# Linear attention: the router's transposes, products and searches moved later in three engines' orders, the last rows normalised by VectorE

## The chip, the core and the metric

The kernel runs on one core of one Trainium2 chip. The metric is the device time of one execution in microseconds, the median over the runs. TensorE does the matrix products and transposes, VectorE (DVE) the elementwise work and searches, ScalarE (ACT) activations and copies, GpSimd (POOL) powers and indirect DMAs; SyncE (SP) issues the other DMAs. A granted TensorE clock of 1.0 is 2.4 GHz and 0.5 is 1.2 GHz.

## The reference, cut to what matters

The program is four blocks of gated cross-attention and feed-forward over x, 2048 rows of 128. The change lies in the third block: its cross-attention is linear, and the feed-forward behind it is a mixture of 8 experts with the best 2 for each row. The router reads the layer-normalised output of the attention.

```python
x = x + tanh(g_xattn[2]) * L2_xattn(layernorm(x), ctx, ...)
#   u = silu(xn @ Wg.T + bg);  v = ctx @ Wv.T + bv
#   q = relu(xn @ Wq.T + bq) ** 2;  k = relu(ctx @ Wk.T + bk) ** 2
#   kv = k.T @ v;  z = q @ sum(k) + EPS;  out = (u * (q @ kv) / z) @ Wo.T + bo
x = x + tanh(g_ffn[2]) * L2_ffn(layernorm(x), ...)
#   probs = softmax(xn @ w_router);  topk_w, topk_idx = top_k(probs, 2)
```

## The kernel before

`linear_attention` (L864) is one stage of the program. Its 2048 rows are 16 tiles of 128, taken as four groups of four tiles. The weights and work buffers stay in SBUF. Each engine has one order written out by hand, and semaphores (`upto`, `wait_ge`) tie the orders together; there is no scheduler. An engine that waits at one instruction holds all that is behind it in its order.

At the start TensorE and VectorE make keys, values and their products from the context for all four groups (`project_context`, `sum_context`, `keys_and_values`). Meanwhile GpSimd gathers the rows of the block before (`fetch_pairs`, L148: two indirect DMAs for each tile, at most four tiles ahead), and VectorE adds them to x (`join`, called by `take`, L926; two additions and one bn_stats a tile). When four tiles are joined, VectorE works out their statistics and GpSimd the scale and offset (`scale_of_group`, L173).

Then TensorE goes through i = 0 to 4. For group i it does the transposes of the normalised rows (L1151, into bank X), the products Q (L1155) and U (L1157), four pairs of products A (L1162) and Z (L1169). One iteration later it does O of that group (L1142). ScalarE normalises the rows (xn, L1057), copies the transposes (L1063), squares q (L1069) and takes silu of U (L1072). VectorE makes qr from Q (L1011), the product ua from A and silu (L1017), and in `finish` (L950) adds the bias rows (L963) and O (L970) to x and takes statistics of the new rows. GpSimd makes their scale and offset (`scale_of_rows`, L901).

The router works on these new rows, group by group: `normal_rows` (L1030, ScalarE, L1039) writes them normalised into rn; SP stores them to DRAM (L894) for the gather of the next stage; `turn_rows` (L1116, TensorE, L1122) transposes them into bank R; `take_rows` (L1043, ScalarE, L1048) copies R into the one buffer rT; `choose` (L1125, TensorE, eight products at L1132) makes the logits in bank L; `rank` (L981, VectorE) copies them (L985, this counts lg_read) and searches the best (L989, L993). `choose(g)` waits for rT of g and for lg_read of g - 1; `turn_rows(g)` waits for the rows of g and for the copy of g - 1. `take_two` (L1175) ends the stage on VectorE; `dispatch` (L1292) follows, and its first steps are VectorE's.

Before the change TensorE does `choose(i - 2)` at the head of iteration i, ahead of O, and `turn_rows(i - 1)` at its end. ScalarE does `take_rows(g - 2)` ahead of a group's normalising, and `normal_rows(g - 1)` last. VectorE does `rank(i - 2)` last in iteration i. The last group's rows are normalised by ScalarE between two copies. On the last group ScalarE also loads a table (L1074, recorded at L90) ahead of `normal_rows`.

Of the kernel before, what the change touches and what calls it, by code (L numbers as in the profile page):

```python
# [10 lines left out]
ACT, ALU = mybir.ActivationFunctionType, mybir.AluOpType  # L11
# [28 lines left out]
def upto(engine, sem, tile, per=1):  # L40

    if isinstance(tile, int) and tile < 0:
        return
    engine.wait_ge(sem, (tile + 1) * per)
# [43 lines left out]
def load_table(nc, m, func):  # L88

    nc.scalar.activation(m.primed[:], m.ln_alpha[:], func)  # L90
# [773 lines left out]
def linear_attention(nc, m, wg, wv, wo, wq, wk, bg, bv, bk, bq, bo, fetch, wr):  # L864
# [18 lines left out]
    with sems(nc, "l2_", *names) as s, nc.Block() as block:  # L883
# [41 lines left out]
        def _(dve):  # L925
# [55 lines left out]
            def rank(g):  # L981
                if not there(g):
                    return
                upto(dve, s.lg_done, g)
                nc.vector.tensor_copy(m.lg[:, group(g), :], L[:, g * G * E:(g + 1) * G * E].rearrange("p (t e) -> p t e", e=E))\  # L985
                    .then_inc(s.lg_read, 1)
                upto(dve, s.lg_read, g)
                for v in range(g * G, (g + 1) * G):
                    out = nc.vector.max(m.tops[:, v, :], m.lg[:, v, :])  # L989
                out.then_inc(s.top_done, 1)  # L990
                upto(dve, s.top_done, g)
                for v in range(g * G, (g + 1) * G):
                    out = nc.vector.max_index(m.idxs[:, v, :], m.tops[:, v, :], m.lg[:, v, :])  # L993
                out.then_inc(s.idx_done, 1)
# [8 lines left out]
            for i in range(GROUPS + 1):  # L1003
                take(i + 1, 0)
                finish(i - 1)
                take(i + 1, 1)
                take(i + 1, 2)
                if there(i):
                    upto(dve, s.q_done, i)
                    upto(dve, s.qq_ready, i - 1, 2)  # L1010
                    nc.vector.tensor_scalar(m.qr[:], Q, bq, 0.0, ALU.add, ALU.max).then_inc(s.qr_ready, 1)  # L1011
                take(i + 1, 3)
                if there(i):
                    upto(dve, s.a_done, i)
                    upto(dve, s.us_ready, i)
                    upto(dve, s.out_done, i - 1)
                    nc.vector.tensor_tensor(ua[:], A[:], us[i % 2], ALU.mult).then_inc(s.ua_ready, 1)  # L1017
                rank(i - 2)
            rank(GROUPS - 1)
            take_two(nc, dve, m, s, GROUPS)  # L1020

        @block.scalar
        def _(act):
            load_table(nc, m, ACT.Silu)
            for g in range(GROUPS):
                upto(act, s.kv_done, g)
                nc.scalar.copy(kvs[g], KV).then_inc(s.kvs_ready, 1)
            act.wait_ge(s.cleared, 2)

            def normal_rows(g):  # L1030
                if not there(g):
                    return
                upto(act, s.row_nmr_ready, g)
                upto(act, s.rT_done, g - 2)
                if g >= 2:
                    act.wait_ge(stored[g % 2], g // 2 * 16)
                for t in range(G):
                    u = g * G + t
                    out = nc.scalar.activation(rn[g % 2][:, t * D:(t + 1) * D], m.x[:, u, :], ACT.Identity,  # L1039
                                               scale=m.rstd[:, u:u + 1], bias=m.nmr[:, u:u + 1])  # L1040
                out.then_inc(s.rn_ready, 1)

            def take_rows(g):  # L1043
                if not there(g):
                    return
                upto(act, s.rT_done, g)
                upto(act, s.lg_done, g - 1)
                nc.scalar.copy(rT, R).then_inc(s.rT_ready, 1)  # L1048

            for g in range(GROUPS):  # L1050
                q = g % 2
                take_rows(g - 2)
                upto(act, s.nmr_ready, g)
                upto(act, s.xT_done, g - 2)
                for t in range(G):
                    u = g * G + t
                    out = nc.scalar.activation(xn[q][:, t * D:(t + 1) * D], m.x[:, u, :], ACT.Identity,  # L1057
                                               scale=m.rstd[:, u:u + 1], bias=m.nmr[:, u:u + 1])
                out.then_inc(s.xn_ready, 1)
                upto(act, s.xT_done, g)  # L1060
                upto(act, s.q_done, g - 2)
                upto(act, s.u_done, g - 2)
                nc.scalar.copy(xnT[q], X[:]).then_inc(s.xnT_ready, 1)  # L1063
                upto(act, s.qr_ready, g)
                upto(act, s.a_done, g - 2)
                upto(act, s.z_done, g - 2)
                for b in range(2):
                    own = lambda tensor: tiles(tensor[:])[64 * b:64 * b + 64, :, S * b:S * b + S]
                    nc.scalar.activation(own(qq[q]), own(m.qr), ACT.Square).then_inc(s.qq_ready, 1)  # L1069
                upto(act, s.u_done, g)  # L1070
                upto(act, s.ua_ready, g - 2)
                nc.scalar.activation(us[q], U, ACT.Silu, bias=bg).then_inc(s.us_ready, 1)  # L1072
                if g == GROUPS - 1:
                    load_table(nc, m, ACT.Exp)  # L1074
                normal_rows(g - 1)
            take_rows(GROUPS - 2)
            normal_rows(GROUPS - 1)
            take_rows(GROUPS - 1)

        @block.tensor  # L1080
        def _(pe):
# [34 lines left out]
            def turn_rows(g):  # L1116
                if not there(g):
                    return
                upto(pe, s.rn_ready, g)
                upto(pe, s.rT_ready, g - 1)  # L1120
                for t in range(G):
                    out = nc.tensor.transpose(R[:, t * P:(t + 1) * P], rn[g % 2][:, t * P:(t + 1) * P], m.ident)  # L1122
                out.then_inc(s.rT_done, 1)

            def choose(g):  # L1125
                if not there(g):
                    return
                upto(pe, s.rT_ready, g)
                upto(pe, s.lg_read, g - 1)
                for t in range(G):  # L1130
                    u = g * G + t
                    out = nc.tensor.matmul(L[:, u * E:(u + 1) * E], rT[:, t * P:(t + 1) * P], wr, start=True, stop=True)  # L1132
                out.then_inc(s.lg_done, 1)

            for i in range(GROUPS + 1):
                g = i - 1
                choose(i - 2)
                if there(g):
                    upto(pe, s.ua_ready, g)
                    upto(pe, s.o_added, g - 1)  # L1140
                    for t in range(G):
                        out = nc.tensor.matmul(O[:, t * D:(t + 1) * D], ua[:, t * P:(t + 1) * P], wo, start=True, stop=True)  # L1142
                    out.then_inc(s.out_done, 1)
                if not there(i):
                    turn_rows(g)
                    continue
                p = i % 2
                upto(pe, s.xn_ready, i)
                upto(pe, s.xnT_ready, i - 1)
                for t in range(G):  # L1150
                    out = nc.tensor.transpose(X[:, t * P:(t + 1) * P], xn[p][:, t * P:(t + 1) * P], m.ident)  # L1151
                out.then_inc(s.xT_done, 1)
                upto(pe, s.xnT_ready, i)
                upto(pe, s.qr_ready, i - 1)
                nc.tensor.matmul(Q, wq, xnT[p], start=True, stop=True).then_inc(s.q_done, 1)  # L1155
                upto(pe, s.us_ready, i - 1)
                nc.tensor.matmul(U, wg, xnT[p], start=True, stop=True).then_inc(s.u_done, 1)  # L1157
                upto(pe, s.kvs_ready, i)
                upto(pe, s.qq_ready, i, 2)
                upto(pe, s.ua_ready, i - 1)  # L1160
                for t in range(G):
                    out = nc.tensor.matmul(A[:, t * P:(t + 1) * P], kvs[i][:, t * D:(t + 1) * D], qq[p][:, t * P:(t + 1) * P],  # L1162
                                           start=True, stop=True)
                out.then_inc(s.a_done, 1)
                if i:
                    pe.wait_ge(s.wz_chain, 3 * (i - 1) + 1)
                for t in range(G):
                    u = i * G + t
                    out = nc.tensor.matmul(ZQ[:, u:u + 1], qq[p][:, t * P:(t + 1) * P], m.ks_all[:, u:u + 1], start=True, stop=True)  # L1169
                out.then_inc(s.z_done, 1)  # L1170
                turn_rows(g)
            choose(GROUPS - 1)


def take_two(nc, dve, m, s, groups):  # L1175
# [850 lines left out]
```

## Time and profile before

| | |
|---|---|
| median of 3 runs | 796.75 us (796.67 to 801.61) |
| profiled execution | 803.01 us |
| its span, first to last instruction | 801.3 us |
| mean granted TensorE clock | 0.803 |
| TensorE (PE) busy | 553.0 us, 69% of the span |
| VectorE busy | 516.3 us, 64% |
| ScalarE busy | 365.4 us, 46% |
| GpSimd busy | 352.5 us, 44% |

The rows further down come from the profiled execution; their times count from the start of its span. An instruction's row has its start, its duration, engine, line, operation, what it writes and reads, how many are merged in the row, and in brackets the idle time of the engine before it with what ended it. The loop over i runs from 396.9 us to about 463.

### The profile page before, as it was taken

What the parts mean: (1) busy time and instruction counts of PE and PEld (TensorE: products, weight loads), DVE (VectorE), ACT (ScalarE), POOL (GpSimd) and SP (SyncE); (2) the same over time, 40 slices, a digit from 0 to 9 for tenths busy, and PEclk for the clock granted to TensorE, in tenths of its full rate; (3) what the DMA queues carried; (4) which work ended last, traced back from release to release, by engine and by line L of the source; (5) the groups of instructions that cost most, each with busy time, mean ns of one, the idle gap of its engine ahead of it and who ended that gap; (6) DMA issues with size and microseconds to landing.
All of it is one profiled execution on the core that took longest, in us unless ns stands there. A gap on an engine that the chain in (4) does not pass through costs nothing. (4 is left out here: it accounts for less than half of the span.)

```text
span 801.3 us, 17107 instructions
## 1 busy us (share of the span) xinstructions
PE 553.0 (69%) x5762; PEld 457.0 (57%) x5762; DVE 516.3 (64%) x1614; ACT 365.4 (46%) x968; POOL 352.5 (44%) x473
## 2 busy tenths in 40 slices
PE   0789981139999739998577539996268897972640
PEld 0467761116787629998545429996157674552540
DVE  4189985874877555554586465664568885677464
ACT  0468842715665214343233315765247772740550
POOL 2257762225453165554583155554886331004440
PEclk9789995558998559998876558999569998985895
DMA  7000000866000002225321002222110000000116
GB/s 237 0 2 2 3 2 0 311 218 211 5 19 22 14 15 67 69 71 148 144 59 28 26 10 58 74 70 52 43 35 25 2 2 27 14 14 0 32 36 157
DMA packets 41110, 46.57 MB, mean 58 GB/s; under 512 B 6144, under 2 KB 33408, under 8 KB 40256
## 3 DMA queue, kind: packets, MB, share of 16 engines
q1 hardware_dynamic: 34912, 33.74, 13.1%
q0 software_dynamic: 5248, 10.76, 6.2%
q8 instruction: 48, 0.79, 0.4%
q10 hardware_dynamic: 864, 0.97, 0.4%
q14 instruction: 38, 0.31, 0.1%
HBM read 32.87 MB, written 12.32 MB: 56 GB/s over the span
## 5 line engine op out<-in xcount | busy, mean ns | idle before, releaser
L1522 POOL DMA_INDIRECT xg<-XN,tok x80 | 83.6, 1044 | 68.7 <-PE bankA L1636 52.1
L1630 PE MATMUL S<-xgT,w 128*128 128x128 f32 x688 | 96.7, 286 | 2.1 <-ACT xgT L1590 2.1
L1622 PE MATMUL PT<-w,probs 128*128 128x128 f32 x640 | 85.9, 278 | 9.6 <-issue 5.1
L1630 PEld LDWEIGHTS S<-xgT,w 128*128 128x128 f32 x688 | 88.4, 201 | 4.2 <-ACT xgT L1590 4.2
L371 POOL TENSOR_TENSOR kexp<-kT,consts 128x512 f32<-128x512 f32 x48 | 49.9, 1039 | 87.2 <-ACT qT L507 87.2
L1622 PEld LDWEIGHTS PT<-w,probs 128*128 128x128 f32 x640 | 78.6, 193 | 11.4 <-issue 11.4
L251 DVE TENSOR_REDUCE rowmax<-S 128x16 f32<-128x1024 f32 x48 | 58.5, 1218 | 34.3 <-PE S L583 34.1
L152 POOL DMA_INDIRECT ctx<-YB,desti x64 | 61.5, 961 | 32.9 <-issue 14.6
L1590 ACT COPY xgT<-bankA 128x128 f32<-128x128 f32 x89 | 23.7, 266 | 97.4 <-PE bankA L1636 97.4
L498 ACT ACTIVATE probs<-probs 128x1024 f32<-128x1024 f32 x48 | 50.8, 1059 | 35.9 <-DVE probs L266 30.3
L598 PE MATMUL PT<-consts,probs 128*128 128x128 f32 x384 | 58.1, 300 | 8.3 <-ACT probs L498 7.9
L598 PEld LDWEIGHTS PT<-consts,probs 128*128 128x128 f32 x384 | 45.8, 152 | 29.0 <-ACT probs L498 21.6
L651 PEld LDWEIGHTS PT<-vexp,PTs 128*64 128x64 f32 x1536 | 54.3, 145 | 4.8 <-issue 4.8
L651 PE MATMUL PT<-vexp,PTs 128*64 128x18 f32 x1536 | 54.8, 215 | 2.2 <-DVE PTs L275 1.5
L1601 ACT ACTIVATE probs<-S,b 128x128 f32<-128x128 f32 x192 | 55.0, 376 | 0.0
L583 PE MATMUL S<-kexp,qT 32*64 32x256 f32 x768 | 36.3, 437 | 14.6 <-POOL kexp L371 12.1
L1548 DVE COPY w<-WA 128x512 f32 x50 | 21.4, 427 | 37.5 <-PE S L1630 31.2
L266 DVE TENSOR_TENSOR probs<-S,rowmax 128x1024 f32<-128x1024 f32 x32 | 39.2, 1224 | 1.1
L1636 PE MATMUL bankA<-consts,xg 128*128 128x128 f32 x89 | 25.8, 289 | 18.2 <-DMA xg<-XN,tok 16.3
L1548 DVE COPY w<-WB 128x512 f32 x39 | 16.9, 434 | 31.7 <-PE S L1630 29.1
L638 PE MATMUL bankB<-wts,ctxT 128*64 128x128 f32 x384 | 35.7, 313 | 0.0
L618 PE MATMUL bankA<-consts,xn 128*128 128x128 f32 x48 | 15.3, 319 | 24.9 <-ACT xn L527 17.8
(323 smaller groups left out, 1344.6 us busy)
## 6 DMA issues: line engine op xcount, KB each, us to landing
YB<-ys SPq DMA_DIRECT2D x72, 64.0 KB
WA<-in_moe SPq DMA_DIRECT2D x1, 4096.0 KB, 17.0
WB<-in_moe SPq DMA_DIRECT2D x16, 256.0 KB, 5.4
WA<-in_moe SPq DMA_DIRECT2D x4, 1024.0 KB
YS<-xg SPq DMA_DIRECT2D x1, 2048.0 KB, 23.3
XN<-probs SPq DMA_DIRECT2D x6, 256.0 KB, 2.3
xg<-XN,tok POOLq DMA_INDIRECT x80, 3.3
ctxT<-in_ctxT SPq DMA_DIRECT2D x1, 1024.0 KB, 14.0
```

The source lines that it names most:

```text
L152: nc.gpsimd.indirect_dma_start(m.yk[t % 4][k], None, m.YB, bass.IndirectOffsetOnAxis(ap=m.desti[:, k, t:t + 1], axis=0))\
L251: nc.vector.tensor_reduce(mx(u), scores, AX_X, ALU.max).then_inc(s.max_done, 1)
L266: nc.vector.tensor_tensor(pr, scores, rows, ALU.subtract).then_inc(s.sub_done, 1)
L371: nc.gpsimd.tensor_tensor(m.kexp[u % 2][:, 0:HQ, :], m.kT[u % 2][:].unsqueeze(1).to_broadcast([P, HQ, P]), m.head_mask.unsqueeze(2).to_bro ...
L498: nc.scalar.activation(pr, pr, ACT.Exp, scale=scale).then_inc(s.exp_done, 1)
L598: out = nc.tensor.transpose(m.PT[:, cc * P:(cc + 1) * P], m.probs[t % 2][:, cc * P:(cc + 1) * P], m.ident)
L651: out = nc.tensor.matmul(m.PT[64 * b:64 * b + 64, cc * VW:(cc + 1) * VW], turned, m.vexp[t % 4][:, b, cc * VW:(cc + 1) * VW], start=True, ...
L1522: nc.gpsimd.indirect_dma_start(m.xg[u % R][:], None, m.XN, bass.IndirectOffsetOnAxis(ap=m.tok[:, u:u + 1], axis=0))\
L1548: nc.vector.tensor_copy(m.w1[q][:], W[:, 0, bass.ds(e1 * F, F)]).then_inc(s.w1_ready, 1)
L1601: out = nc.scalar.activation((z if selu else hT)[q][:, c * P:(c + 1) * P], H_[q][:, c * P:(c + 1) * P], ACT.Identity if selu else func[lay ...
L1622: out = nc.tensor.matmul(Y[p][:, 0:D], hT[p][:, k * P:(k + 1) * P], m.w2[p][:, k * D:(k + 1) * D], start=(k == 0), stop=(k == FC - 1))
L1630: out = nc.tensor.matmul(H_[q][:, k * P:(k + 1) * P], m.w1[q][:, k * P:(k + 1) * P], m.xgT[q][:], start=True, stop=True)
```

## The change

In TensorE's order `choose(i - 2)` moves from the head of an iteration to its end, behind Z. `turn_rows` moves from the end of an iteration to the next one, between U and A. `turn_rows` and `choose` of the last two groups follow the last O. In ScalarE's order `take_rows(g - 2)` moves from ahead of the group's normalising to behind its silu (and, for the last group, behind the table load), just ahead of `normal_rows(g - 1)`. In VectorE's order each `rank` moves one iteration later, and `rank(2)` stands behind the loop; behind it VectorE normalises the rows of the last group itself (four tensor_scalar operations), and `rank(3)` follows. ScalarE no longer normalises that group.

```diff
@@ vector
-                rank(i - 2)
+                rank(i - 3)
+            rank(GROUPS - 2)
+            g = GROUPS - 1
+            upto(dve, s.row_nmr_ready, g)
+            upto(dve, s.rT_done, g - 2)
+            dve.wait_ge(stored[g % 2], g // 2 * 16)
+            for t in range(G):
+                u = g * G + t
+                out = nc.vector.tensor_scalar(rn[g % 2][:, t * D:(t + 1) * D], m.x[:, u, :], m.rstd[:, u:u + 1],
+                                              m.nmr[:, u:u + 1], ALU.mult, ALU.add)
+            out.then_inc(s.rn_ready, 1)
             rank(GROUPS - 1)
             take_two(nc, dve, m, s, GROUPS)
@@ scalar
             for g in range(GROUPS):
                 q = g % 2
-                take_rows(g - 2)
                 upto(act, s.nmr_ready, g)
...
                 if g == GROUPS - 1:
                     load_table(nc, m, ACT.Exp)
+                take_rows(g - 2)
                 normal_rows(g - 1)
             take_rows(GROUPS - 2)
-            normal_rows(GROUPS - 1)
             take_rows(GROUPS - 1)
@@ tensor
             for i in range(GROUPS + 1):
                 g = i - 1
-                choose(i - 2)
                 if there(g):
...
                     out.then_inc(s.out_done, 1)
                 if not there(i):
-                    turn_rows(g)
                     continue
...
                 nc.tensor.matmul(U, wg, xnT[p], start=True, stop=True).then_inc(s.u_done, 1)
+                turn_rows(i - 2)
                 upto(pe, s.kvs_ready, i)
...
                 out.then_inc(s.z_done, 1)
+                choose(i - 2)
+            for g in range(GROUPS - 2, GROUPS):
                 turn_rows(g)
-            choose(GROUPS - 1)
+                choose(g)
```

## Rows read from the trace of the kernel before

**Rows 1.** Waits, 396.9 to 463.2 us: who waits, for whom, total, times, longest.
```profile
DVE x L970 <- PE PT L1142: 8.6, 3, 3.3
```

**Rows 2.** Timeline: ua, choose and O, then the next two O.
```profile
416.75 0.68 DVE L1017 TENSOR_TENSOR w<-PT,kexp 128x512 f32<-128x512 f32 x1
...
419.47 1.87 PE L1132 MATMUL S<-router_w,mask 128*128 128x8 f32 x8 [0.68 <-ACT mask L1048]
...
421.19 2.05 PE L1142 MATMUL PT<-wts,w 128*128 128x128 f32 x8
...
435.69 2.05 PE L1142 MATMUL PT<-wts,w 128*128 128x128 f32 x8
...
449.65 2.06 PE L1142 MATMUL PT<-wts,w 128*128 128x128 f32 x8
```

**Rows 3.** Timeline: group 2's normalising and transposes, and the last gather.
```profile
420.89 1.65 ACT L1057 ACTIVATE kexp<-x,nmr,rstd 128x128 f32<-128x128 f32 x4 [1.48 <-POOL nmr L179]
...
423.04 1.06 PE L1151 MATMUL bankA<-consts,kexp 128*128 128x128 f32 x4
...
424.85 0.94 POOL L152 DMA_INDIRECT ctx<-YB,desti  x1 [0.30 <-issue]
```

**Rows 4.** Windows: stretch, length, busy time by engine, granted clock, DMA.
```profile
431.80:445.90 14.10, 12.61 (x46) 9.14 (x46) 6.91 (x39) 6.64 (x14) 1.60 (x4) 0.53 0.08 21
```

**Rows 5.** Timeline: the stage's own steps in groups 2 and 3.
```profile
419.93 1.13 DVE L963 SCALAR_TENSOR_TENSOR x<-rows,qgate,x 128x128 f32<-128x128 f32 x4
...
428.25 0.73 DVE L1011 TENSOR_SCALAR qr<-S,cols 128x512 f32<-128x512 f32 x1
...
429.98 1.13 PE L1162 MATMUL PT<-w,ctx 128*128 128x128 f32 x8 [3.21 <-issue]
...
430.94 1.16 PE L1169 MATMUL bankB<-ks_all,w 128*128 128x1 f32 x8
...
439.28 2.07 PE L1155 MATMUL S<-probs,wts 128*128 128x512 f32 x2 [0.67 <-ACT probs L1063]
...
443.13 2.05 PE L1162 MATMUL PT<-w,mask 128*128 128x128 f32 x8
...
443.80 1.28 ACT L90 ACT_TABLE_LOAD   x1
```

**Rows 6.** Windows of 1 us: the granted clock (PEclk) as it changes.
```profile
404.00:405.00 1.00, 0.89 (x7) 0.70 (x7) 0.87 (x6) 0.87 (x2) 0.69 (x2) 0.89 0.12 25
...
431.00:432.00 1.00, 1.00 (x9) 1.00 (x8) 0.82 (x3) 1.00 (x3) 1.00 (x1) 0.76 0.00 0
...
445.00:446.00 1.00, 1.00 (x9) 0.94 (x8) 0.79 (x2) 0.99 (x5) 0.00 (x0) 0.91 0.00 0
```

**Rows 7.** Timeline: rows of group 1, nmr and xn of group 3.
```profile
430.49 1.63 ACT L1039 ACTIVATE probs<-x,nmr,rstd 128x128 f32<-128x128 f32 x4
...
432.07 0.20 POOL L179 TENSOR_TENSOR nmr<-mean,rstd 128x4 f32<-128x4 f32 x1
...
433.81 1.65 ACT L1057 ACTIVATE kexp<-x,nmr,rstd 128x128 f32<-128x128 f32 x4
```

**Rows 8.** Timeline: the tail, from rank(2) to the last rank.
```profile
454.77 0.18 DVE L985 COPY lg<-S 128x32 f32<-128x32 f32 x1
...
455.88 0.16 DVE L993 FIND_INDEX8 idxs<-tops,lg 128x8 uint32<-128x8 f32 x1
...
456.18 1.65 ACT L1039 ACTIVATE probs<-x,nmr,rstd 128x128 f32<-128x128 f32 x4 [8.01 <-POOL nmr L908]
...
457.88 1.12 PE L1122 MATMUL S<-consts,probs 128*128 128x128 f32 x4 [6.18 <-ACT probs L1039]
...
459.68 1.88 PE L1132 MATMUL S<-router_w,mask 128*128 128x8 f32 x8 [0.68 <-ACT mask L1048]
461.59 0.19 DVE L985 COPY lg<-S 128x32 f32<-128x32 f32 x1 [5.55 <-PE S L1132]
```

**Rows 9.** Timeline of a later stage: VectorE normalising eight tiles.
```profile
675.90 2.14 DVE L1212 TENSOR_SCALAR probs<-x,rstd,nmr 128x128 f32<-128x128 f32 x8 [2.77 <-PEq L227]
```

## Prediction

> **What bounds the kernel now.** The chain of waits on the page covers only 3% of the span and never reaches this stage, so it says nothing here. I read in this order: the waits of the stretch 396.9 to 463.2 us, then the timeline of that stretch engine by engine, then its windows with the granted clock. I write "group n" for the loop's groups 0 to 3, and T, Q, U, A, Z, O for TensorE's own work on a group (transposes at L1151, then L1155, L1157, L1162, L1169, L1142); turn, choose, take, rank and normal are the router's functions.
>
> The waits show VectorE idle for 8.6 us in three pieces until an O has ended [rows 1]. The timeline shows why. VectorE's product ua for group 1 ends at 416.75 + 0.68 = 417.43, and O needs nothing more, yet O runs at 421.19, right behind choose(0), which waited for ScalarE's copy of turn(0) [rows 2]. The same stands at O of group 2 (435.69) and of group 3 (449.65) [rows 2]. So the router's small products sit in front of the main chain three times.
>
> Not all of this is on the path. For group 2, ScalarE's normalising (420.89, 1.65 us) waited for GpSimd's nmr, and GpSimd issues gathers until 424.85 + 0.95 [rows 3]. T of group 2 could therefore start at 422.54 at the earliest and did at 423.04 [rows 3]. From group 3 on, TensorE is the bound: in 431.8 to 445.9 it is busy 12.61 of 14.10 us at a granted clock of 0.53, and GpSimd is nearly idle [rows 4].
>
> **The change part by part, walked in times of the profiled execution.** Nothing differs before 417.4, since for groups 0 and 1 each engine keeps its order until turn(0).
>
> *O of group 1 before the router.* It starts at 417.5, not at 421.19. This is 3.7 us early, but T still waits for xn: 422.54 + 0.06 = 422.6, a gain of 0.4 us on TensorE. VectorE gains more: its additions for group 1 can follow the bias additions, which end at 419.93 + 1.13 = 421.06, and the qr that stands behind them at 428.25 comes free some 2.2 us earlier, at 426.1 [rows 5]. T of group 2 takes 1.06 [rows 3] and ScalarE's copy 0.68 up to the next product (457.88 + 1.12 to 459.68 [rows 8]), so Q starts at 424.35. Q at the half clock takes 2.07, and Q with U 3.85 (439.28 to 443.13) [rows 5]. qr then starts at 426.45, bound by Q and no longer by VectorE, and U ends at 428.2.
>
> *turn(0) between U and A.* From qr to A is 429.98 - 428.25 = 1.73 [rows 5], so A could run at 428.2, just when U ends. Now turn(0) comes first: 1.12 at the half clock [rows 8], some 0.6 at the full one (an estimate, the same row at twice the clock). I take 0.9: A at 429.1, a gain of 0.9.
>
> *choose(0) between Z and O.* A and Z take 432.10 - 429.98 = 2.1 at the full clock [rows 5], so choose(0) starts at 431.2. It holds O for 421.19 - 419.47 = 1.72 at the half clock [rows 2], about half of that at the full one. The trace lets the full clock end at 431.8 in this step [rows 6], so I take 1.72: O of group 2 at 432.95, where it was 435.69. The gain is 2.75. So choose is not out of O's way. It has only stopped waiting for ScalarE and has moved from behind ua to beside it (ua ends at about 431).
>
> *xn of group 3.* It ran at 433.81, behind take(1) [rows 7]. Now ahead of it stand take(0) and normal(1), which end at 429.1 + 0.9 + 1.65 = 431.7, and GpSimd's nmr, at 432.27 if nothing moved there [rows 7]. xn ends at 434.0 at the latest, before O does: T follows O's start by 1.85 (423.04 - 421.19) and so starts at 434.8. The whole gain of 2.75 reaches T, and Q starts at 436.55.
>
> *Group 3.* VectorE's additions and statistics for group 2 start with the end of O at 432.95 + 2.06 = 435.0 and take 3.06 (454.77 less the end of the last O, 449.65 + 2.06 [rows 2, 8]), to 438.1; qr waits for Q until 436.55 + 2.07 = 438.65 in any case. From qr to A, 1.73 would give 440.4; U ends at 436.55 + 3.85 = 440.4; then turn(1) at the half clock: A at 441.5, where it was 443.13. A and Z take 2.1 at the full clock; A alone takes 2.05 at the half clock [rows 5], both some 3.9 (an estimate, twice the row of Z and A less their overlap). In before the full clock came back at about 445.1 [rows 6], inside Z; I take 2.6. choose(1) starts at 444.1. It also waits for the copy of rank(0), which VectorE now does behind ua (444.1 as well), and for take(1) behind the table load, which ends 1.95 after U (443.80 + 1.28 less 443.13 [rows 5]): 442.35, and 0.7 for the copy, 443.05. O of group 3: 444.1 + 1.72 = 445.85, where it was 449.65. The gain is 3.8. rank(0) has moved behind ua of group 3: with its 1.27 [rows 8] and the bias additions (1.13, [rows 5]) VectorE is free at about 447.1, and O ends at 447.9, so that move is covered by 0.8; under a fast clock it would not be. normal(1) and normal(2) and their stores come 0.5 to 2 us earlier and nothing waits for them.
>
> *The tail, which gives some back.* Before, the additions, statistics and so on of group 3 bring VectorE free 5.12 us after O (449.65 to 454.77). Then rank(2) runs beside GpSimd's power, normal(3) starts on ScalarE at 456.18, and the last rank at 461.59: 6.82 from 454.77 [rows 8]. In the new order rank(1) stands at 454.77's place, and choose(2) waits for its copy (lg_read), because the logits share a bank; turn(2) and its copy, from 447.9 to about 449.7, are done by then. So: rank(1)'s copy at 450.97, choose(2) at 451.2, 1.91 to its end (459.68 to 461.59), rank(2) from 453.15 for 1.27 (454.77 to 455.88 + 0.16) [rows 8]. normal(3) now queues behind rank(2) on VectorE: not at 452.4, when nmr is there (456.18 - 454.77 = 1.41 on), but at 454.45. Four of its operations take 1.11 (8 of the same form take 2.14 at L1212, [rows 9]: 0.34 + 3 x 0.257), where ScalarE took 1.65. Then turn(3) to the last rank, 457.88 to 461.59 = 3.71: the last rank at 459.3. From 450.97 that is 8.3 instead of 6.8, so the tail is 1.5 longer: 2.05 of queueing and waiting more, 0.54 less for normal. The DMA of the last rows starts at 455.5, over 4 us before the stage ends, and is covered; SP's queue holds nothing else by then.
>
> Sum: 3.8 - 1.5 = 2.3 us less, 461.59 to 459.3. What follows is one chain of VectorE on the ranked values, so the stage's end moves the program's end by as much. The profiled execution (801.3 span, 803.01 its own time) would come to 800.7; it lies 6.3 above the median of before, and a difference taken inside it is set against the median: 796.75 - 2.3 = 794.4.
>
> *A rule beside the rows.* In the rows the granted clock rose to full at the end of U in the first group (0.89 in 404 to 405), after half clock through T, Q and U, but in group 3 only 2 us after U [rows 6]. The Trainium skill (TensorE: Matmul & The Clock Gate, Part 1) says that the half rate is the default and that activity releases the throttle. This speaks against the change: before, turn, choose, O and T of group 2 follow each other almost without a gap and Q runs at the full clock, while in the new order TensorE stands idle from about 419.5 to 422.6. By the rule alone the sum would be rival two; by the row of the first group it is the sum above.
>
> **The rivals.** One: the full clock is granted from the end of the second U on. Then turn(0) costs 0.6 and each choose 0.9. O of group 2 runs at 431.8, T waits for xn until 434.0, Q and U take 2.1 instead of 3.85, A of group 3 waits for qq until 438.3, choose(1) for the table load and take(1) until 440.8, and O comes at 441.7, 7.9 earlier. With the tail's 1.5 that is 6.4 less: 790.3. For it: turn, A, Z, choose and O of a group now follow one another with hardly a gap. Against: in group 3 the mean clock was 0.53 though TensorE was busy for 12.6 of 14.1 us [rows 4].
>
> Two, the slower side: the clock stays at half from 418 on. Place: A and Z of groups 2 and 3, each 3.9 instead of 2.1, with turn and choose now on either side of them. A of group 2 at 429.35, O at 435.0, A of group 3 at 443.55, O at 449.2: 0.45 earlier, and the tail's 1.5 makes it 1.0 slower: 797.8. It decides from the point where the O of group 3 starts later than 448.2. For it: the new gap before T. Against: A of the first three groups took 1.13 in before (one of them in [rows 5]).
>
> Three: the change acts as forecast, but the executions take the other level seen in before. Its runs lie at 796.67, 796.75 and 801.61 with one program, a step of 4.9, so 794.4 + 4.9 = 799.3. For it: the profiled execution lies there too. Against: two of three runs do not.
>
> **How the numbers follow.** The forecast has 0.52, with its own range 792.5 to 796.5 (choose and turn at either clock); rival one 0.13, rival two 0.2, rival three 0.15. The predicted time is 794.4. The range reaches to 790.5, leaving out half of rival one and what lies below, and to 799.0, leaving out half of rival three: 790.5 to 799.0. About 1% (8 us) is what a measurement of this kernel tells from no change. Even rival one stays inside that, so faster by over 1% gets 0.03, slower by over 1% gets 0.02, and within 1% gets 0.95.
>
> **What would show it.** In the changed profile O of group 1 starts at about 417.5 while T of group 2 stays within 0.5 us of 422.6; VectorE's 8.6 us of waiting for O shrinks but does not vanish, since choose still stands ahead; the O of group 3 starts 3 to 4.5 us earlier; choose(2) starts only behind the copy of rank(1); VectorE's normal(3) starts right behind rank(2), and 8.3 us lie from the end of the last statistics to the last rank. The forecast is wrong if choose runs before ua ends, if the last O gains under 2 us, or if the stage ends over 5 us earlier.

## The result, and the profile after

The changed kernel takes 789.27 us (median of 20 runs, 785.27 to 795.26), the kernel before 796.58 us over 20 runs (789.79 to 801.61). The ratio is 0.9918, with a 95% interval of 0.9900 to 0.9937: by it 6.5 us less, 5.0 to 8.0 (the two medians differ by 7.3). The forecast was 794.4, with a range down to 790.5. So the sign was right and the size was not: the gain is nearly three times the 2.3 us of the sum. The rival with the full clock had 790.3.

The profiled execution of the changed kernel has a span of 785.0 us (786.98 its own time). Its stage begins 8.76 us earlier than in before (the first normalising at 388.12 instead of 396.88), in code that is the same; in the other traces of both orders it begins between 388 and 395. So I compare inside the stage. From the first normalising to the copy of the last rank before took 461.59 - 396.88 = 64.7 us, the changed kernel takes 444.47 - 388.12 = 56.4. Both traces of before used below come from long executions (803.01 and 801.15 us, where the median is 796.58), so a stage time set against them rather overstates the gain.

Line numbers moved: O is now L1150, T L1158, Q L1162, U L1164, A L1170, Z L1177, turn L1131, choose L1141, xn L1066, take L1058; VectorE's normal is L1026. The first view is the timeline of TensorE and of qr, xn and nmr, answering to [rows 2, 3, 5, 7]; add 8.76 to a time to set it beside those rows.

```profile
409.50 1.16 PE L1150 MATMUL PT<-wts,w 128*128 128x128 f32 x8
...
413.86 1.12 PE L1158 MATMUL bankA<-consts,kexp 128*128 128x128 f32 x4 [3.21 <-ACT kexp L1066]
...
415.65 2.07 PE L1162 MATMUL S<-probs,wts 128*128 128x512 f32 x2 [0.68 <-ACT probs L1072]
...
417.76 0.75 DVE L1011 TENSOR_SCALAR qr<-S,cols 128x512 f32<-128x512 f32 x1 [0.23 <-PE S L1162]
...
418.96 0.60 PE L1131 MATMUL S<-consts,probs 128*128 128x128 f32 x4
...
419.50 1.13 PE L1170 MATMUL PT<-w,ctx 128*128 128x128 f32 x8
...
421.28 1.04 PE L1141 MATMUL S<-router_w,mask 128*128 128x8 f32 x8
...
421.77 0.20 POOL L179 TENSOR_TENSOR nmr<-mean,rstd 128x4 f32<-128x4 f32 x1
...
422.03 1.64 ACT L1066 ACTIVATE kexp<-x,nmr,rstd 128x128 f32<-128x128 f32 x4
...
422.18 1.14 PE L1150 MATMUL PT<-wts,w 128*128 128x128 f32 x8
...
423.73 0.66 PE L1158 MATMUL bankA<-consts,kexp 128*128 128x128 f32 x4 [0.41 <-ACT kexp L1066]
...
425.06 1.13 PE L1162 MATMUL S<-probs,wts 128*128 128x512 f32 x2 [0.68 <-ACT probs L1072]
...
428.11 1.13 PE L1170 MATMUL PT<-w,mask 128*128 128x128 f32 x8 [0.63 <-issue]
...
430.77 1.06 PE L1141 MATMUL S<-router_w,mask 128*128 128x8 f32 x8 [0.74 <-ACT mask L1058]
...
431.68 1.46 PE L1150 MATMUL PT<-wts,w 128*128 128x128 f32 x8
```

O of group 1 (409.50) is followed by T only when ScalarE's normalising ends (3.21 us idle), so its early start gained T no more than 0.4 us. From turn(0) at 418.96 to choose(1), every product has its short duration: choose 1.04 where [rows 2] has 1.87, T 0.66 where [rows 3] has 1.06, Q 1.13 where group 3 had 2.07 and A 1.13 where it had 2.05 [rows 5]. The windows say the same (columns as in [rows 4], 14.1 us each as there):

```profile
418.60:432.70 14.10, 11.64 (x80) 9.40 (x80) 10.89 (x55) 10.63 (x23) 2.42 (x4) 0.98 0.07 21
432.70:444.47 11.77, 6.13 (x27) 5.16 (x25) 6.21 (x45) 1.17 (x2) 1.21 (x2) 0.50 0.16 45
```

The granted clock is 0.98 from turn(0) to the last O and 0.50 in the tail; in before, group 3 had 0.53 [rows 4]. VectorE's waiting for O, the 8.6 us of [rows 1], is down to this row of the waits:

```profile
DVE x L970 <- PE PT L1150: 0.8, 2, 0.5
```

The tail, answering to [rows 8]: the copy of rank(1) at 436.20 lets choose(2) go, rank(2) follows, normal(3) on VectorE queues behind it although GpSimd's nmr is ready at 437.59, and the last rank starts at 444.47.

```profile
436.20 0.18 DVE L985 COPY lg<-S 128x32 f32<-128x32 f32 x1
...
436.54 1.84 PE L1141 MATMUL S<-router_w,mask 128*128 128x8 f32 x8 [2.54 <-DVE lg L985]
...
437.39 0.20 POOL L908 TENSOR_TENSOR nmr<-row_mean,rstd 128x4 f32<-128x4 f32 x1
...
438.42 0.19 DVE L985 COPY lg<-S 128x32 f32<-128x32 f32 x1 [0.94 <-PE S L1141]
...
439.61 1.10 DVE L1026 TENSOR_SCALAR probs<-x,rstd,nmr 128x128 f32<-128x128 f32 x4
...
440.77 1.11 PE L1131 MATMUL S<-consts,probs 128*128 128x128 f32 x4 [2.39 <-DVE probs L1026]
...
444.47 0.19 DVE L985 COPY lg<-S 128x32 f32<-128x32 f32 x1 [3.76 <-PE S L1141]
```

### The profile page after: what moved, and what is told of

The parts are those of the page before. It is cut to its first block and busy times, and to the rows that moved or that the text cites. A ratio compares the mean times of both kernels' runs of the same rounds, so it can differ in the third digit from the quotient of the medians.

```text
span 785.0 us, 17107 instructions
## 1 busy us (share of the span) xinstructions
PE 535.7 (68%) x5762; PEld 443.5 (56%) x5762; DVE 518.2 (66%) x1618; ACT 363.4 (46%) x964; POOL 354.1 (45%) x473
## 5 line engine op out<-in xcount | busy, mean ns | idle before, releaser
L152 POOL DMA_INDIRECT ctx<-YB,desti x64 | 61.7, 964 | 31.1 <-issue 14.1
L598 PE MATMUL PT<-consts,probs 128*128 128x128 f32 x384 | 54.5, 287 | 8.2 <-ACT probs L498 7.8
L598 PEld LDWEIGHTS PT<-consts,probs 128*128 128x128 f32 x384 | 42.8, 145 | 28.6 <-ACT probs L498 21.8
L651 PEld LDWEIGHTS PT<-vexp,PTs 128*64 128x64 f32 x1536 | 51.8, 139 | 4.8 <-issue 4.8
L651 PE MATMUL PT<-vexp,PTs 128*64 128x18 f32 x1536 | 52.3, 211 | 2.8 <-DVE PTs L275 1.8
```

What stands on the lines that cost most here:

```text
L152: nc.gpsimd.indirect_dma_start(m.yk[t % 4][k], None, m.YB, bass.IndirectOffsetOnAxis(ap=m.desti[:, k, t:t + 1], axis=0))\
L598: out = nc.tensor.transpose(m.PT[:, cc * P:(cc + 1) * P], m.probs[t % 2][:, cc * P:(cc + 1) * P], m.ident)
L651: out = nc.tensor.matmul(m.PT[64 * b:64 * b + 64, cc * VW:(cc + 1) * VW], turned, m.vexp[t % 4][:, b, cc * VW:(cc + 1) * VW], start=True, ...
```

## The experiments

All stage times run from the start of the first normalising to the start of the last rank's copy, in one trace each. "Last O" is the start of O of group 3, counted from the same point. Program ratios are against the kernel before on the same chip, with their intervals.

| kernel | stage, us | last O, us | program to before |
|---|---|---|---|
| before, two traces | 64.7, 64.7 | 52.8, 52.8 | |
| changed, three traces | 56.4, 56.2, 59.1 | 43.6, 43.8, 45.7 | 0.9918 (0.9900 to 0.9937) |
| changed order, last rows by ScalarE | 55.0 | 43.6 | 0.9879 (0.9827 to 0.9932) |
| old order, last rows by VectorE | 63.2 | 51.8 | 0.9961 (0.9925 to 0.9997) |
| before, idle products in one pause | 63.3 | 51.3 | 1.0013 (0.9977 to 1.0049) |
| changed, choose(0), choose(1) twice | 59.9 | 46.5 | 0.9951 (0.9918 to 0.9985) |
| choose behind U, last rows by ScalarE | 55.3 | 42.7 | 0.9881 (0.9844 to 0.9918) |
| the same, rank(0) ahead of ua | 53.6 | 41.9 | 0.9883 (0.9852 to 0.9914) |
| changed order, last rows by ScalarE, idle products in the tail | 57.5 | 45.5 | 0.9898 (0.9841 to 0.9955) |
| changed, pause before T of group 3 | 60.9 | 47.7 | 0.9974 (0.9942 to 1.0007) |
| changed, turn at its old place | 59.9 | 46.7 | 0.9947 (0.9917 to 0.9978) |

**Is the clock a property of the order, or chance?** The kernel before and the changed kernel were traced again, with no edit.

> The kernel before, unchanged, for a second trace. The stage is measured from the first normalising of group 0 to the copy of the last rank: 64.7 us in the first trace of before, 56.4 in the trace after. Theory (the new order also keeps TensorE busy in one piece, so that the full clock is granted through group 3): 63 to 66.5 us here again, with the half clock over most of group 3's T, Q, U. Rival (the granted clock differs from one execution to the next whatever the order, and the two first traces happened to differ): the full clock stands over group 3 here, and the stage takes 58 to 61 us.

> The changed kernel, unchanged, for a second trace. Theory: 55.5 to 58 us for the stage, full clock from the turn(0) of the loop's third group to the last O in one stretch of over 10 us. Rival (chance of the clock): the half clock returns within group 3 and the stage takes 60 to 63 us, as the prediction had it.

Before took 64.7 us again, the changed kernel 56.2. The half clock stood over T, Q, U and A of group 3 in both traces of the old order and in neither of the new one. Two kernels further down keep the old order of TensorE and show that this is not all there is to it. TensorE's rows of group 3 in the second trace of before (choose, O, Q, A), then the same in the second of the changed kernel:

```profile
431.55 1.88 PE L1132 MATMUL S<-router_w,mask 128*128 128x8 f32 x8 [0.68 <-ACT mask L1048]
433.28 2.06 PE L1142 MATMUL PT<-wts,w 128*128 128x128 f32 x8
...
436.87 2.08 PE L1155 MATMUL S<-probs,wts 128*128 128x512 f32 x2 [0.68 <-ACT probs L1063]
...
440.72 2.05 PE L1162 MATMUL PT<-w,mask 128*128 128x128 f32 x8
```

```profile
427.68 1.04 PE L1141 MATMUL S<-router_w,mask 128*128 128x8 f32 x8
428.57 1.14 PE L1150 MATMUL PT<-wts,w 128*128 128x128 f32 x8
...
431.36 1.12 PE L1162 MATMUL S<-probs,wts 128*128 128x512 f32 x2 [0.68 <-ACT probs L1072]
...
434.50 1.13 PE L1170 MATMUL PT<-w,mask 128*128 128x128 f32 x8 [0.73 <-issue]
```

**The two parts of the change apart.** First the order without VectorE's normalising, then VectorE's normalising without the order.

```diff
@@ changed kernel, vector and scalar
...
-            for t in range(G):
-                u = g * G + t
-                out = nc.vector.tensor_scalar(rn[g % 2][:, t * D:(t + 1) * D], m.x[:, u, :], m.rstd[:, u:u + 1],
-                                              m.nmr[:, u:u + 1], ALU.mult, ALU.add)
-            out.then_inc(s.rn_ready, 1)
...
             take_rows(GROUPS - 2)
+            normal_rows(GROUPS - 1)
             take_rows(GROUPS - 1)
```

> The changed order, with the last group's rows normalised by ScalarE again. Theory of the prediction's tail (VectorE's normalising queues behind rank(2), which waits for choose(2), which waits for rank(1)): from the last statistics to the last rank 6.8 to 7.0 us instead of 8.3, the program 1.4 us faster than the changed kernel, about 0.990 of before. Rival (VectorE's shorter operations, 1.1 against 1.65 us, decide): 0.5 us slower than the changed kernel.

The stage took 55.0 us, 1.3 to 1.4 less than the first two traces of the changed kernel, and the tail 445.33 - 438.51 = 6.82, to the hundredth what it was in before [rows 8]. ScalarE starts 0.04 us after nmr, while VectorE still waits for choose(2); rank(2) begins at 440.72:

```profile
438.51 0.18 DVE L985 COPY lg<-S 128x32 f32<-128x32 f32 x1
...
439.69 0.20 POOL L908 TENSOR_TENSOR nmr<-row_mean,rstd 128x4 f32<-128x4 f32 x1
439.93 1.65 ACT L1040 ACTIVATE probs<-x,nmr,rstd 128x128 f32<-128x128 f32 x4 [3.01 <-POOL nmr L908]
...
445.33 0.19 DVE L985 COPY lg<-S 128x32 f32<-128x32 f32 x1 [3.34 <-PE S L1133]
```

So the part that gives the last rows to VectorE costs 1.4 us of the stage in this order. For the whole program it is not shown, as the intervals of 0.9879 and 0.9918 overlap.

The reverse: the old order, with the four tensor_scalar operations behind rank(2) and ScalarE's taken out.

```diff
@@ kernel before, vector and scalar
                 rank(i - 2)
+            g = GROUPS - 1
+            upto(dve, s.row_nmr_ready, g)
...
+            for t in range(G):
+                u = g * G + t
+                out = nc.vector.tensor_scalar(rn[g % 2][:, t * D:(t + 1) * D], m.x[:, u, :], m.rstd[:, u:u + 1],
+                                              m.nmr[:, u:u + 1], ALU.mult, ALU.add)
+            out.then_inc(s.rn_ready, 1)
             rank(GROUPS - 1)
...
-            normal_rows(GROUPS - 1)
```

> The old order, with only the last group's rows normalised by VectorE. Theory: here rank(2) has ended (456.04) when GpSimd's nmr comes (456.15), so nothing queues and only 1.65 - 1.10 = 0.5 us are gained: 0.999 to 1.000 of before. Rival (this part carries a good share of the gain): 0.995 or less.

Its tail took 452.24 - 445.95 = 6.29 us instead of 6.82, the 0.5 expected. The stage was 1.5 shorter: the other 1.0 lies ahead of the last O, where TensorE's order is that of before and the full clock was back at Q of group 3. Q and A of that group:

```profile
430.32 1.12 PE L1163 MATMUL S<-probs,wts 128*128 128x512 f32 x2 [0.68 <-ACT probs L1072]
...
433.59 1.13 PE L1170 MATMUL PT<-w,mask 128*128 128x128 f32 x8 [1.28 <-issue]
```

So the old order does not always have the half clock there. The interval, 0.9925 to 0.9997, leaves room for the 0.999 expected and excludes neither side.

**Can the old order be helped by holding the clock?**

```diff
@@ kernel before, tensor
                 nc.tensor.matmul(U, wg, xnT[p], start=True, stop=True).then_inc(s.u_done, 1)
+                if i == 2:
+                    for _ in range(3):
+                        nc.tensor.matmul(X[:], wg, xnT[p], start=True, stop=True)
```

> The kernel before, with three idle products (the shape of U, into the transposes' bank, which is free then) behind U of the third group only. They fill the 3.2 us in which TensorE waits for A there, and are nobody's input. Theory (the half clock over group 3 is what makes the old order long, and it comes from that pause): the full clock stays through choose, O, T, Q and U of group 3, and the stage takes 59 to 61.5 us instead of 64.7. Rival (the order alone makes the difference, and the clock is beside the point): 64.7 to 65.5 us, whatever the clock does. If the clock stays at half in group 3, the run tells neither.

63.3 us: less than 64.7, more than the 59 to 61.5 expected, and no difference for the program. The idle products end at 421.84; the clock outlived them by some 3.7 us, and with them a wait of 0.67 us ahead of choose(1), and then fell while TensorE was busy (stretches of 1 us; the clock is the third number from the end):

```profile
424.40:425.40 1.00, 0.71 (x7) 0.72 (x7) 0.93 (x8) 1.00 (x4) 0.00 (x0) 1.00 0.05 10
425.40:426.40 1.00, 1.00 (x7) 1.00 (x7) 0.76 (x3) 0.77 (x3) 0.00 (x0) 0.59 0.00 0
426.40:427.40 1.00, 1.00 (x7) 1.00 (x6) 0.00 (x0) 0.00 (x0) 0.00 (x0) 0.50 0.03 8
```

O of group 2 and T of group 3 ran at half, Q, U and A of group 3 at full, as they did in the kernel just above, which has no such products. So nothing shows that the products brought the full clock to Q, U and A, and the theory fell in this form: filling that one pause does not hold the full clock through group 3.

**Is choose on the path in the new order?**

```diff
@@ changed kernel, tensor
-                for t in range(G):
+                for t in list(range(G)) * times:
                     u = g * G + t
                     out = nc.tensor.matmul(L[:, u * E:(u + 1) * E], rT[:, t * P:(t + 1) * P], wr, start=True, stop=True)
...
-                choose(i - 2)
+                choose(i - 2, 2)
```

> The changed kernel, with the eight products of choose(0) and choose(1) done twice in the loop. Theory (choose stands on the path ahead of O also in the new order, at the full clock): about 0.9 us for each; part of the first is covered, as T of group 3 waits for its normalising anyway: the last O 1.3 to 1.8 us later, the stage 57.6 to 58.2 us instead of 56.3. Rival (choose lies beside ua and costs nothing): 56.3 to 56.6 us. If the full clock ends sooner, 59 us or more.

59.9 us, the third case. choose(0) took 1.93 instead of 1.04 and moved O by 0.8; choose(1) began 0.8 later, ran into the half clock and took 3.14, and the last O came 2.9 us later:

```profile
421.53 1.93 PE L1141 MATMUL S<-router_w,mask 128*128 128x8 f32 x16
...
431.90 3.14 PE L1141 MATMUL S<-router_w,mask 128*128 128x8 f32 x16 [0.74 <-ACT mask L1058]
434.90 2.05 PE L1150 MATMUL PT<-wts,w 128*128 128x128 f32 x8
```

So choose does stand ahead of O in the new order, as the prediction said, and its price hangs on the clock. Not all of the 3.5 us belongs to the added products: the third trace of the changed kernel, further down, has the half clock at choose(1) without them, and 59.1 us.

**Does a pause bring the half clock back?** T of group 3 waits for the statistics of group 2 as well. No work is added.

```diff
@@ changed kernel, tensor
                 upto(pe, s.xnT_ready, i - 1)
+                if i == 3:
+                    upto(pe, s.row_mean_ready, 2)
                 for t in range(G):
```

> The changed kernel, with T of group 3 waiting for the statistics of group 2 besides: a pause of about 3 us on TensorE, no work added. By the order alone T, Q and all behind them come 2.6 us later, the stage takes 58.5 to 59.2 us instead of 56.3, and the products keep their full-clock durations (Q 1.13, A 1.13, choose 1.06, O 1.14 to 1.46). Theory (the unbroken work of TensorE holds the full clock through group 3): after the pause half-clock rows come back (Q 2.07, A or O 2.05, choose 1.88), and the stage takes 61 us or more. Rival (the clock of this stretch doesn't hang on the pause): 58.5 to 59.2 us.

60.9 us, 0.1 short of the theory's figure and 1.7 above the rival's. T, Q and U behind the pause have half-clock durations, A and choose(1) short ones again (both 1.06):

```profile
424.06 1.14 PE L1150 MATMUL PT<-wts,w 128*128 128x128 f32 x8
428.50 1.09 PE L1160 MATMUL bankA<-consts,kexp 128*128 128x128 f32 x4 [3.30 <-DVE row_mean L978]
430.25 2.07 PE L1164 MATMUL S<-probs,wts 128*128 128x512 f32 x2 [0.67 <-ACT probs L1072]
432.12 1.91 PE L1166 MATMUL S<-probs,wts 128*128 128x512 f32 x2
```

The pause moved T by 2.9 us (38.5 after the start of the stage instead of 35.6) and the last O by 4.2. The Trainium skill (TensorE: Matmul & The Clock Gate, Part 1) has activity as what releases the throttle; here the trace agrees, Q at 2.07 behind 3.30 us of idle and at 1.13 without. It is one trace, and the fall need not come at once: in before, A of group 2 still took 1.13 behind 3.21 us of idle [rows 5], and the clock fell at 431.8 [rows 6].

**Which move carries the gain?** turn goes back behind an iteration's products, choose stays where the change put it.

```diff
@@ changed kernel, tensor
-                turn_rows(i - 2)
...
                 choose(i - 2)
-            for g in range(GROUPS - 2, GROUPS):
-                turn_rows(g)
-                choose(g)
+                turn_rows(i - 1)
+            choose(GROUPS - 2)
+            turn_rows(GROUPS - 1)
+            choose(GROUPS - 1)
```

> The changed kernel with turn back at the end of an iteration, behind choose and ahead of the next O, so that only choose has moved. Theory: O of group 2 waits 0.7 us more, the last O for ScalarE's rows of group 2 behind the table load, 1.3 us: 57.5 to 58 us for the stage instead of 56.3, so most of the gain is choose's. Rival (turn's move carries the gain, since its copy by ScalarE was what choose waited for): 60 us or more.

59.9 us lies between the two, 0.1 short of the rival's figure. The last O came 3.1 us later than in the first trace of the changed kernel. turn(1) ahead of O took 0.9 from its start to that of O; the clock fell behind it, so that O took 1.92 instead of 1.14, and choose(1) and turn(2) ahead of the last O were at half again (1.88 and 1.09):

```profile
424.47 1.92 PE L1150 MATMUL PT<-wts,w 128*128 128x128 f32 x8
...
433.83 1.88 PE L1141 MATMUL S<-router_w,mask 128*128 128x8 f32 x8 [0.74 <-ACT mask L1058]
```

The change without turn's move is thus worth 4.8 us of the stage against the traces of before, and by the program's ratio 4.2 us (1.8 to 6.6). turn's move is worth 3.6 against the first trace of the changed kernel but 0.8 against its third, which has the half clock at choose(1) too. The programs' intervals, 0.9947 and 0.9918, overlap, so a share of turn's own is not shown.

**A better order.** choose goes behind U of the next iteration, so that O follows Z at once; ScalarE keeps the last rows.

```diff
@@ changed kernel, tensor
+                choose(i - 3)
                 turn_rows(i - 2)
...
-                choose(i - 2)
+            choose(GROUPS - 3)
             for g in range(GROUPS - 2, GROUPS):
```

> The changed order with ScalarE normalising the last rows and choose moved once more, behind U of the iteration after, ahead of turn, so that O follows Z at once; choose(1) comes behind the last O. Theory: A of group 3 0.4 us later, the last O 1.2 us earlier, choose(1) and turn(2) covered by the statistics: 53.5 to 54.1 us for the stage, where the changed order with ScalarE's normalising took 54.9; about 0.987 of before. Rival (the products at the end of the loop are what keeps the clock up, and it falls sooner without them): 55 us or more.

55.3 us, the rival's figure but not for the rival's reason: O of group 3 and choose(1) behind it still had the full clock (1.16 and 0.96). The last O did start 0.9 us earlier, but VectorE had become late: behind ua stand rank(0), the reciprocals and the bias additions, which end at 437.55 + 1.13 = 438.68, when O had ended at 437.19.

```profile
435.29 0.69 DVE L1017 TENSOR_TENSOR w<-PT,kexp 128x512 f32<-128x512 f32 x1 [2.15 <-PE PT L1163]
435.89 0.18 DVE L985 COPY lg<-S 128x32 f32<-128x32 f32 x1
...
437.55 1.13 DVE L963 SCALAR_TENSOR_TENSOR x<-rows,qgate,x 128x128 f32<-128x128 f32 x4
```

So rank(0) went into the 2.15 us that VectorE waits for A there:

```diff
@@ that kernel, vector
                 if there(i):
+                    rank(i - 3)
                     upto(dve, s.a_done, i)
...
-                rank(i - 3)
+                if i == GROUPS:
+                    rank(i - 3)
```

> As the kernel with choose behind U and ScalarE's last rows, and rank(0) done by VectorE ahead of ua of group 3, where it waits for A anyway, not behind it. Theory (there rank(0), the reciprocals and the bias additions behind ua ended after the last O and held the additions by 1.7 us): the additions follow the last O at once, the stage takes 53.5 to 54 us; 0.986 of before. Rival (the copy of rank(1), which waits for choose(1) behind the last O, or ScalarE's rows decide): 55 to 55.5 us as without it.

53.6 us, as expected and the shortest stage of all, but rank(0) is little more than half of the 1.7 us won. From ua to the additions it is 438.64 - 436.10 = 2.5 us instead of 3.5, which is 1.0; A of group 3 came 0.7 us sooner after the stage's start by the clock earlier in the stage (turn(0) 0.66 here, 1.06 there). VectorE is still the later one, as the additions start 0.6 after the end of O. The program's 0.9883 (0.9852 to 0.9914) is not to be told from that of the other kernels with ScalarE's last rows.

**The tail's clock.**

```diff
@@ changed order with ScalarE's last rows, tensor
                 turn_rows(g)
+                if g == GROUPS - 2:
+                    for _ in range(2):
+                        nc.tensor.matmul(X[:], wg, xnT[1], start=True, stop=True)
                 choose(g)
```

> The changed order with ScalarE normalising the last rows, and two idle products of U's shape behind turn(2), where TensorE waits 2.5 us for rank(1). If the half clock in the tail can be lifted by such work: turn(3) and choose(3) at the full clock, 1.2 us less, 53.6 to 54 us for the stage. If it comes too late or not at all, the products delay choose(2) and turn(3): 55 to 56 us.

57.5 us, a miss for both figures, but not by the tail: from the end of the last O to the last rank it took 9.9 us, as without the products. choose(2) right behind them did have the full clock, 1.02 instead of 1.85, but turn(3) and choose(3), behind a wait of 1.76 us, were at half again:

```profile
442.95 1.02 PE L1133 MATMUL S<-router_w,mask 128*128 128x8 f32 x8
```

The 2.5 us were lost ahead of the added products, where the code is the same as in the kernel with ScalarE's rows. There choose(1) and the last O took 1.06 and 1.52, here:

```profile
435.76 1.88 PE L1133 MATMUL S<-router_w,mask 128*128 128x8 f32 x8 [0.74 <-ACT mask L1049]
437.49 2.05 PE L1142 MATMUL PT<-wts,w 128*128 128x128 f32 x8
```

So the full clock can end sooner in the new order too. A third trace of the unchanged changed kernel was to show whether it does so there.

> The changed kernel, unchanged, for a third trace. The stage gained 8.4 us in the first two traces, the program 6.5 (5.0 to 7.9) over its runs. If the clock sometimes ends sooner in the new order too (as it did at choose(1) in the kernel with products in the tail), the stage takes 57.5 to 59 us here in some executions; otherwise 56.2 to 56.5 again, and the difference lies outside the stage, in code that is the same.

59.1 us, with the same program: turn(0) and A of group 2 at half (1.06 and 1.90), and the full clock gone at choose(1) and at the last O:

```profile
431.95 1.88 PE L1141 MATMUL S<-router_w,mask 128*128 128x8 f32 x8 [0.74 <-ACT mask L1058]
433.68 2.05 PE L1150 MATMUL PT<-wts,w 128*128 128x128 f32 x8
```

The three traces average 57.2 us, 7.5 less than before's two, which lies inside the program's interval of 5.0 to 8.0. Chance of the clock alone does not make the gain: the longest stage of the changed kernel, 59.1 us, is 4.1 shorter than the shortest of the four traces with the old order of TensorE (64.7, 64.7, 63.3, 63.2).

## Why the prediction was wrong, step by step

*O of group 1 ahead of the router: right.* In before's times T of group 2 started at 413.86 + 8.76 = 422.62 (forecast 422.6), Q at 424.41 (424.35), qr at 426.52 (426.45), bound by Q. The 3.7 us that O gained were worth 0.4 on TensorE.

*turn(0) and choose(0): right in place, wrong in size.* "I take 1.72" for choose(0) ahead of O, and 0.9 for turn(0), were prices at or near the half clock. From their start to that of the product behind them they took 0.90 and 0.54. O of group 2 came at 430.94 instead of 432.95: 2.0 of the 6.1 us by which the forecast missed the end of the stage (453.23 for 459.3). The two make 1.2 of it; the rest is Q and U, 3.31 to turn(0) instead of 3.85, and A and Z, 1.78 instead of 2.1 (Z's row in [rows 5], 1.16, had run into the half clock; here it took 0.95).

*xn of group 3: the bound was loose, and not what decided.* GpSimd's nmr came at 430.53, 1.5 earlier than in before, where I had left it unmoved; T waited only 0.41 us for xn. With the old time T would have waited until 434.0, as in rival one, whose last O is 1.3 us behind the measured one.

*Group 3: the failed step.* The forecast let T, Q, U and turn(1) run at the half clock, because they did in before. They ran at full: from T to Q 1.33 instead of 1.75, from Q to A 3.05 instead of 4.95 us. With A, Z and choose(1) (3.57 instead of 4.35) the last O came 9.2 us earlier than in before, not 3.8: 3.4 of the 6.1 us lie between O of group 2 and the last O, and 0.6 more in that O and what follows it up to rank(1)'s copy. In all eight traces of the changed order and of kernels that add no pause to it and leave turn where it put it, the full clock stood from the O ahead of T of group 3 to Z of that group. Even the third trace of the changed kernel, the worst, has its last O 7.0 us earlier than before. Of the four traces of the old order, two had the half clock over all of T, Q, U and A of group 3 and two over T alone.

*The tail: right.* 8.27 us from the copy of rank(1) to the last rank, forecast 8.3, and the kernel with ScalarE's rows gave the 1.4 us back.

So the mechanism was in the main rival one's, to which I gave 0.13. It said 6.4 less, and the runs say 6.5, but so close a hit is partly luck: in the first trace the stage gained 8.4 us, as xn and the last O held it up less than that walk had, and in the third 5.6, with the half clock at turn(0), A of group 2, choose(1) and the last O. What spoke against it, the mean clock of 0.53, was taken from one trace of the old order. Rival two's clock did not come: Q and U of group 2 ran at half, in the third trace turn(0) and A as well, and then the full clock was back. That the idle time ahead of T cost it is not shown, as in the two old-order kernels with edits Q of group 2 took 2.08 and 2.07 behind a T that had waited only 0.44 us. Rival three's two levels are not seen, as the runs of each kernel spread over 10 to 12 us.

What stays open: what exactly the granted clock follows. Behind an added pause of 3.3 us the half clock came back, yet with the old order's pause filled it fell all the same while TensorE was busy. No run held the new order at half through group 3, so how much of the 6.5 us is order alone is not measured. The forecast's walk with half clock gave 2.3 and rival one's at full 6.4. That the order itself counts is seen from Z to the last O in two traces with a like clock there (Z at 0.95 in both, choose(1) at 1.87 and 1.88): in the old order with VectorE's last rows it took 6.3 us (434.55 to 440.82), in the third trace of the changed kernel 3.4 (430.26 to 433.68).

## What to carry to other kernels

When an order changes how densely an engine works, its granted clock is an unknown of the change, not a constant taken over from the trace of before: work the sum at both levels and keep both in the range. An operation moved to an engine that is shorter at it can still lose, if it queues there behind work that waits for others; here 1.10 us on VectorE lost to 1.65 us on ScalarE. When the main chain gets faster, look again at what was just covered: rank(0) behind ua, covered by 0.8 us in the forecast, became the bound in a faster order, and moving it into a gap took 1.0 us off.

## What the runs showed of the hardware that was not expected

The same program takes 56.2 and 59.1 us for one stage in two executions, and the granted clock is what differs: turn(0) and A of its iteration, choose(1) and the last O at 0.66 to 1.14 us in the one and 1.06 to 2.05 in the other. The Trainium skill (TensorE: Matmul & The Clock Gate, Part 1) says that the window by which the clock is set runs free of the kernel's start, so that the place of the change varies from run to run. The three traces show such places, choose(1) in the third against the last O in the first; that this is their reason, no run here shows. And the clock fell to half in a stretch of 1 us in which TensorE was busy throughout (0.59 in 425.40 to 426.40, 1.00 in the one before), in the kernel with the filled pause, right behind Z, turn and choose with a wait of 0.67 us among them.
